# The gated layer as seven products of half matrices, ALiBi's factor moved into V, and exponentials of 1024 columns

### Which function is being tuned?

```python
xn = layernorm(x)                               # x: 4 x 4096 x 1024
q, k, v = heads(xn@Wq+bq), heads(xn@Wk+bk), heads(xn@Wv+bv)     # 16 heads of 64
scores = q @ k.T / 8 + slope[h] * (key_pos - query_pos)
attn = softmax(scores) @ v                      # a term in query_pos alone drops out of softmax
a = attn @ Wo + bo
h = silu(xn @ w1.T * s1) * (xn @ w2.T * s2)     # 4096 wide: "the gated layer"
h = gelu(h @ h1.T * s3)                         # exact gelu, 4096 x 4096
h = gelu(h @ h2.T * s4)                         # 4096 x 4096
out = x + a + h @ w3.T * s5
```

### Which lines change?

Three things are changed. The gated layer is computed on half matrices: for each pair of weight blocks (half the hidden units each) and each pair of 512-token blocks there are seven products of 4 x 128 rows, some of them made of sums of weight halves (by GpSimd) or of sums of the activations (by VectorE). Each "fill" is now one such product for w1 (bank 6, ahead) and for w2 (bank 7, behind), four matmuls each; VectorE moves or adds every product into sums in SBUF, and tanh reads those. There are 224 gated fills, 6 batches without one, and then the output projection. ALiBi's factor exp(slope x position) is put into V and its column of ones, by VectorE as it evicts V, so that the exponentials need no bias by tile and take two tiles, 1024 columns, in one instruction; the ring of four score banks becomes two pairs. The weights of the gated layer are loaded once and not twice, the output projection has 20 result tiles and not 8, and the stage behind attention starts from the same places with its operands in the other set of tiles.

The diff, cut: lines that are taken away stand in the kernel above, and only those added, with their surroundings, are shown.

```diff
+def tiles(P):
+    return [(kt, s) for kt in range(PK0[P], NKT) for s in (0, 1) if kt >= KT0[2 * P + s]]
+BATCHES = []
+for _g, (_qc, _P) in enumerate(GROUPS):
+    _t = tiles(_P)
+    for _i in range(0, len(_t), 4):
+        BATCHES.append((_g, [_t[_i + _k:_i + min(_k + 2, 4)] for _k in (0, 2) if _i + _k < len(_t)]))
...
+NG, NIDLE, NWO = 224, 6, 22
+FILL = [("gated", f // 7, f % 7) for f in range(NG)] + [("none", 0, 0)] * NIDLE + [("wo", k, 0) for k in range(NWO)]
+assert len(FILL) == NB
+RES = {1: (0, 0), 4: (0, 1), 5: (1, 1), 6: (1, 0)}
+DONE_OF = [(f // 7, f % 7) for f in range(NG) if f % 7 in RES]
+R_OF = {f: r for r, f in enumerate(f for f in range(NG) if f % 7 in RES)}
+NR = len(DONE_OF)
+R_TO = [sum(g % 7 in RES for g in range(f + 1)) for f in range(NG)]
...
+    def own_quarter(T, i, t):
+        return XN[:, 0, T, 4 * i:4 * i + 4, 512 * t:512 * t + 512]
+    def gate_weight(j, hf, i):
+        return WG[(2 * j + hf) % 4][:, :, 4 * i:4 * i + 4, :]
...
+        def gated(f, w, lo, hi):
+            _, n, i = FILL[f]
+            j, T = n // 2, n % 2
             if lo == 0:
+                if f:
+                    e.wait_ge(s_b[w], f)
+                else:
+                    q_evicted(Q_LAST[6 + w])
+                if i == 0 and T == 0:
+                    e.wait_ge(l_w[2 * j % 4], 16 * (2 * j // 4 + 1))
+                elif 2 <= i < 6 and T == 0:
+                    e.wait_ge(s_ws, 4 * j + {2: 2, 3: 2, 4: 4, 5: 3}[i])
+                if i in (2, 3, 5, 6) and j == 0:
+                    e.wait_ge(s_gt, 4 * T + {2: 2, 3: 3, 5: 3, 6: 4}[i])
+            weight = (gate_weight(j, 0, 1), gate_weight(j, 0, 0), XW[1], XW[0], XW[2], gate_weight(j, 1, 0),
+                      gate_weight(j, 1, 1))[i][:, w, :, :]
+            value = (own_quarter(T, 1, 0), own_quarter(T, 0, 0), TS[T]["t2"], own_quarter(T, 0, 1),
+                     own_quarter(T, 1, 1), TS[T]["t3"], TS[T]["t4"])[i]
+            for c in range(lo, hi):
+                t = e.matmul(BK[6 + w], weight[:, c, :], value[:, c, :], start=(c == 0 and i in (0, 1, 5)), stop=(c == 3),
+                             skip_group_check=True)
+            if hi == 4:
+                t.then_inc(s_f[w], 1)
...
+        def fill_before(b, h):
+            if FILL[b][0] == "gated":
+                gated(b, 0, 2 * h, 2 * h + 2)
+            elif FILL[b][0] == "wo":
+                project(FILL[b][1], 2 * h, 2 * h + 2)
+        def fill_behind(b):
+            if FILL[b][0] == "gated":
+                gated(b, 1, 0, 4)
+            elif FILL[b][0] == "wo":
+                project(FILL[b][1], 4, 8)
+        def scores(b):
+            g, slots = BATCHES[b]
+            qc, P = GROUPS[g]
+            if OPENS[b]:
+                q_evicted(g)
+            for u, slot in enumerate(slots, U0[b]):
+                m = M_OF[u]
+                if m >= 2:
+                    e.wait_ge(s_exp, m - 1)
+                elif m == 1:
+                    q_evicted(Q_LAST[3])
+                for k, (kt, s) in enumerate(slot):
+                    ko = KOFF[P] + (kt - PK0[P]) * 128
+                    t = e.matmul(PS2[m % 2][:, 512 * k:512 * k + 512], K[64 * s:64 * s + 64, ko:ko + 128],
+                                 Q[64 * s:64 * s + 64, qc, P, :], start=True, stop=True, tile_position=(64 * s, 0))
+                t.then_inc(s_qk, 1)
+        def values(b, k):
+            g, slots = BATCHES[b]
+            qc, P = GROUPS[g]
+            if k >= len(slots):
+                return
+            u = U0[b] + k
+            e.wait_ge(s_exp, M_OF[u] + 1)
+            for c, (kt, s) in enumerate(slots[k]):
                 first = kt == KT0[2 * P + s]
                 if first and g:
                     e.wait_ge((s_ca, s_cb)[s], g)
                 elif first:
+                    q_evicted(Q_LAST[4 + s])
                 vo = VOFF[kt] + (P - P0[kt]) * 130 + 65 * s
                 for qb in range(4):
+                    t = e.matmul(side_bank(s)[:, qb, :], eT[u % 4][:, 512 * c + 128 * qb:512 * c + 128 * qb + 128],
...
+                fill_before(b, 0)
+            if b:
+                values(b - 1, 1)
             if b - 1 in G_DONE:
                 transposed(G_DONE[b - 1])
             if b < NB:
+                fill_before(b, 1)
...
+        def gate(f):
+            r = R_OF[f]
+            _, n, i = FILL[f]
+            hid, _ = hid_tc(r)
+            e.wait_ge(s_b[0], f + 1)
+            if r >= 2:
+                e.wait_ge(s_ho, r - 1)
+            e.activation(TH[r % 2][:, :], {1: SX, 4: SZ, 5: SX, 6: SY}[i][0][:, :], AF.Tanh, bias=0.0,
+                         scale=ws[:, hid:hid + 1]).then_inc(s_th, 1)
...
+                for u, slot in enumerate(BATCHES[b][1], U0[b]):
+                    w = 512 * len(slot)
+                    e.wait_ge(s_qk, u + 1)
+                    e.activation(eT[u % 4][:, 0:w], PS2[M_OF[u] % 2][:, 0:w], AF.Exp, scale=0.125).then_inc(s_exp, 1)
             if b - 1 in G_DONE:
                 context(G_DONE[b - 1])
...
+        def evict_values(n):
+            _, kt, pa, pb = UNITS[n]
+            vo, m = VOFF[kt] + (pa - P0[kt]) * 130, 2 * (pb - pa)
+            e.wait_ge(s_u, n + 1)
+            e.tensor_tensor(V[:, vo:vo + m * 65].rearrange("p (m c) -> p m c", c=65)[:, :, 0:64],
+                            BK[unit_bank(n)][:, 0:m * 64].rearrange("p (m r) -> p m r", r=64),
+                            factors[:, 2 * pa:2 * pb, kt].unsqueeze(2).to_broadcast([128, m, 64]), ALU.mult
+                            ).then_inc(s_uv, 1)
...
+        def gated_sum(T, k):
+            x11, x12, x21, x22 = [own_quarter(T, i, t) for i, t in ((0, 0), (0, 1), (1, 0), (1, 1))]
+            ts = TS[T]
+            if k:
+                e.wait_ge(s_gt, 4 * T + min(k, 2))
+            if k == 0:
+                e.tensor_tensor(ts["t3"][:, :, :], x22, x12, ALU.subtract).then_inc(s_gt, 1)
+            elif k == 1:
+                e.tensor_tensor(ts["t2"][:, :, :], ts["t3"][:, :, :], x11, ALU.add).then_inc(s_gt, 1)
+            elif k == 2:
+                e.tensor_tensor(x12, x12, x11, ALU.subtract).then_inc(s_gt, 1)
             else:
+                e.tensor_tensor(ts["t4"][:, :, :], x21, ts["t2"][:, :, :], ALU.subtract).then_inc(s_gt, 1)
+        def take(f, w):
+            _, n, i = FILL[f]
+            bank = BK[6 + w]
+            e.wait_ge(s_f[w], f + 1)
+            if i in (0, 2, 3, 4):
+                if f >= 7:
+                    e.wait_ge((s_tm, s_ho)[w], R_TO[f - 2])
+                elif i == 3:
+                    e.wait_ge((s_tm, s_ho)[w], 1)
+                e.tensor_copy({0: SX, 2: SY, 3: SX, 4: SZ}[i][w][:, :], bank).then_inc(s_b[w], 1)
+            else:
+                s = {1: SX, 5: SX, 6: SY}[i][w][:, :]
+                e.wait_ge(s_b[w], f - {1: 0, 5: 1, 6: 3}[i])
+                e.tensor_tensor(s, s, bank, ALU.add).then_inc(s_b[w], 1)
+        def finish(f):
+            r = R_OF[f]
+            hid, _ = hid_tc(r)
+            sums = {1: SX, 4: SZ, 5: SX, 6: SY}[f % 7]
+            th = TH[r % 2][:, :]
+            e.wait_ge(s_th, r + 1)
+            e.scalar_tensor_tensor(th, th, 1.0, sums[0][:, :], ALU.add, ALU.mult).then_inc(s_tm, 1)
+            e.wait_ge(s_tm, r + 1)
+            e.wait_ge(s_b[1], f + 1)
+            if r >= NHO:
+                e.wait_ge(l_ho[r % NHO], 16 * HO_CNT[r - NHO])
+            e.scalar_tensor_tensor(HO[r % NHO][:, :], sums[1][:, :], ws[:, 32 + hid:33 + hid], th,
+                                   ALU.mult, ALU.mult).then_inc(s_ho, 1)
...
+        e.wait_ge(s_q, 32)
+        gated_sum(0, 0)
+        gated_sum(0, 1)
+        for b in range(NB + 1):
+            if b and FILL[b - 1][0] == "gated":
+                take(b - 1, 1)
+            elif b and FILL[b - 1][0] == "wo":
+                projected(FILL[b - 1][1])
+            if b - 2 in R_OF:
+                finish(b - 2)
+            if b in G_DONE:
+                normalised(G_DONE[b])
+            if b < NG:
+                take(b, 0)
+            if b < 6:
+                gated_sum((b + 2) // 4, (b + 2) % 4)
+            if b >= SUM0:
+                operand_sums(0, b - SUM0)
+        for k in range(NWO, 32):
+            projected(k)
...
+        def load_half(q):
+            j, hf = q // 2, q % 2
+            e.dma_start(WG[q % 4][:, :, :, :], w12[j + 16 * hf]).then_inc(l_w[q % 4], 16)
+        def weight_sums(j):
+            w11, w12_, w21, w22 = [gate_weight(j, hf, i) for hf, i in ((0, 0), (0, 1), (1, 0), (1, 1))]
+            e.wait_ge(l_w[2 * j % 4], 16 * (2 * j // 4 + 1))
+            e.wait_ge(l_w[(2 * j + 1) % 4], 16 * ((2 * j + 1) // 4 + 1))
+            if j:
+                e.wait_ge(s_f[0], 7 * (2 * j - 1) + 4)
+                e.wait_ge(s_f[1], 7 * (2 * j - 1) + 4)
+            e.tensor_tensor(XW[0][:, :, :, :], w21, w22, ALU.add).then_inc(s_ws, 1)
+            e.wait_ge(s_ws, 4 * j + 1)
+            e.tensor_tensor(XW[1][:, :, :, :], XW[0][:, :, :, :], w11, ALU.subtract).then_inc(s_ws, 1)
```

(146 more changed lines are left out.)

308 lines of the change are left out of this document (96 added, 212 removed).

### What did one profiled run look like?

How to read it: one execution, slowest core, us unless ns; L and a number is a source line. 1 busy time by engine, 2 the same in 40 slices (tenths; PEclk the granted TensorE clock), 3 DMA queues, 4 the chain that set the end, 5 groups by cost and what they waited for, 6 DMA issues and landing times.

```text
span 2832.9 us, 58751 instructions; the slowest of 8 cores (2815.5 to 2832.9 us)
## 1 busy us (share of the span) xinstructions
PE 2766.2 (98%) x20367; PEld 1658.0 (59%) x20516; DVE 1444.1 (51%) x2666; ACT 1291.2 (46%) x2312; POOL 338.4 (12%) x555
## 2 busy tenths in 40 slices
PE   6999998989999999999999999999999999999999
PEld 3544444444444446666666666666666666666666
DVE  5522222222232356666566666666666766666664
ACT  4538887878889843333233223233332223233231
POOL 3310001001001011111111011111110011111101
PEclk9999999999999999999999999999999999999999
DMA  8597787896644578777877887778777888788765
GB/s 187 141 157 109 106 111 82 99 97 85 89 74 70 103 139 147 132 129 125 132 130 126 225 155 128 127 130 131 123 132 205 168 133 132 126 134 133 125 136 107
DMA packets 133164, 362.53 MB, mean 128 GB/s; under 512 B 30800, under 2 KB 53456, under 8 KB 132304
## 3 DMA queue, kind: packets, MB, share of 16 engines
q0 software_dynamic: 77184, 262.18, 61.8%
q1 hardware_dynamic: 53392, 85.42, 11.5%
q10 hardware_dynamic: 2304, 11.17, 1.2%
HBM read 564.24 MB, written 56.62 MB: 219 GB/s over the span
## 4 chain that ended last, share of the span: by engine, by line
PE 93%; DMA 2%; issue 2%; ACT 1%; DVE 1%; another core or an unknown queue 0%; POOL 0%; DVEq 0%; POOLq 0%; ACTq 0%; SPq 0%
PE PS L521 62%; PE PS L422 16%; PE PS L437 5%; PE PS L453 4%; PE PS L400 2%; PE PS L419 2%; PE PS L381 1%; PE PS L371 1%; DMA out<-AC 1%; DMA Wk<-Wk 1%; DMA xin<-xk 1%; ACT eT L591 1%; ACT Q L580 0%; PE PS L462 0%; DVE st L661 0%
## 5 line engine op out<-in xcount | busy, mean ns | idle before, releaser
L610 ACT ACTIVATE ROW<-ROW,cv 128x342 f32<-128x342 f32 (+1 forms) x384 | 222.8, 580 | 950.2 <-DVE ROW L813 950.2
L591 ACT ACTIVATE eT<-PS,p 128x512 bf16<-128x512 f32 x972 | 593.4, 695 | 106.3 <-PE PS L437 103.6
L422 PE MATMUL PS<-XN,W 128*128 128x512 bf16 x1927 | 541.6, 383 | 13.3 <-issue 3.8
L521 PE MATMUL PS<-Bh,W 128*128 128x342 bf16 (+1 forms) x2688 | 402.9, 308 | 0.0
L521 PE MATMUL PS<-Ah,W 128*128 128x342 bf16 (+1 forms) x2496 | 374.2, 308 | 0.0
L521 PEld LDWEIGHTS PS<-Bh,W 128*128 128x128 bf16 x2688 | 261.3, 97 | 132.0
L521 PEld LDWEIGHTS PS<-Ah,W 128*128 128x128 bf16 x2496 | 242.7, 97 | 122.5
L727 DVE SCALAR_TENSOR_TENSOR TH<-TH,PS 128x512 f32<-128x512 f32 x128 | 87.8, 686 | 396.7 <-ACT TH L571 396.7
L521 PE MATMUL PS<-Bt,X 128*128 128x342 bf16 (+1 forms) x1792 | 280.1, 308 | 0.0
L521 PE MATMUL PS<-Bt,W 128*128 128x342 bf16 (+1 forms) x1792 | 280.1, 308 | 0.0
L453 PEld LDWEIGHTS PS<-V,eT 128*128 128x128 bf16 x3888 | 191.6, 98 | 130.3 <-issue 7.5
(11 more groups left out here) (89 smaller groups left out, 2481.1 us busy)
## 6 DMA issues: line engine op xcount, KB each, us to landing
W<-h2sl POOLq DMA_DIRECT2D x192, 512.0 KB, 6.7
W<-h1sl POOLq DMA_DIRECT2D x156, 512.0 KB, 6.7
W<-w POOLq DMA_DIRECT2D x64, 512.0 KB, 9.8
W<-w_d SPq DMA_DIRECT2D x48, 512.0 KB, 6.2
xin<-xk SPq DMA_DIRECT2D x32, 512.0 KB, 6.0
W<-h_d SPq DMA_DIRECT2D x24, 512.0 KB, 7.0
w_d<-w3sl POOLq DMA_DIRECT2D x8, 1024.0 KB, 18.6
out<-AC POOLq DMA_DIRECT2D x32, 256.0 KB, 5.2
```

What stands on the lines that cost most here:

```text
L422: t = e.matmul(bank, W12[j % NW12][:, 0 if kind == "w1" else 1, i, :], own(i, tc), start=(i == 0), stop=(i == 7))
L521: m = e.matmul(bank[:, 0:n], W[r][:, c, :], ops[PRODUCTS[r]][:, c, 0:n], start=(c == 0), stop=(c == 15))
L591: e.activation(eT[(n + k) % 8][:, :], BK[RING[M_OF[n + k] % 4]], AF.Exp, bias=p2[:, h * 32 + kt:h * 32 + kt + 1], scale=0.125).then_inc(s_ ...
L610: e.activation(R_[:, 0:n], R_[:, 0:n], AF.Gelu, bias=0.0, scale=cv[:, c0:c0 + 1]).then_inc(s_ac, 1)
```

### How fast was the old version?

| | |
|---|---|
| measured, median of 3 (lowest to highest) | 2830.52 us (2826.92 to 2834.61) |
| the profiled execution | 2834.44 us, span 2832.9 us |
| spans of the 8 cores | 2815.5 to 2832.9 us |
| PE (TensorE matmul) busy | 2766.2 us, 98% |
| DVE (VectorE) busy | 1444.1 us, 51% |
| ACT (ScalarE) busy | 1291.2 us, 46% |
| POOL (GpSimd) busy | 338.4 us, 12% |
| chain that ended last | PE 93%, DMA 2%, issue 2%, ACT 1%, DVE 1% |

### What did the forecast say?

It took TensorE to bound the attention stage: 2830 - 56 (matmuls) - 8 (fewer waits) + 10 (late banks, batches without a fill, V's eviction) = 2776 us, with 2772 us put as likeliest for shared slack; range 2748 to 2802 us.

### What happened to the run time?

Change in run time: +0.54%.

| | before | after |
|---|---|---|
| measured, median (lowest of the runs) | 2830.44 us (2826.92) | 2845.65 us (2842.03) |
| ratio of after to before, 95% interval | | 1.0054, 1.0044 to 1.0065 |
| the profiled execution, its slowest core's span | 2832.9 us | 2840.4 us |
| spans of the 8 cores | 2815.5 to 2832.9 us | 2825.9 to 2840.4 us |
| VectorE busy | 1444.1 us | 1772.5 us |

The forecast was 2772 us.

A forecast was written before the change was run, and what follows sets the result against it.

The forecast's parts named there:

- 256 matmuls of 512 columns fewer: Gated layer in the attention stage: 1792 matmuls in place of 2048, at 0.219 us each, take 56 us off TensorE's path.
- The last stage: The stage after attention: claimed to stay as it is, at 1769 us.
- The wait of 5.9 us for a result tile: TensorE's wait in the attention stage: twenty result tiles should remove most of its 5.9 us.
- The exponentials: ScalarE in the attention stage: fewer, longer exponentials relieve it of part of 593 us, a doubled one paying its fixed part once.
- The way to the slower side that was named: Attention stage: tighter coupling of TensorE, ScalarE and VectorE loses 0.3 us in each of 252 batches, 76 us; slower's chance 0.03.
- late banks at group ends: Attention stage: VectorE, busy over 70% but not the bound, empties banks late where normalisation is added; 5 us.
- 2.2 us of work in a batch of 3.1 us: VectorE's moves, sums and finishing instructions in the gated layer: about 15.2 us for seven batches, 2.2 us of each.
- the 5 to 10 us that the prediction took off for fewer waits: Attention stage: more result tiles and fewer, longer exponentials on ScalarE save 5 to 10 us of waits.
- The prediction had 2 us for it: First stage: V's eviction on VectorE adds about 2 us.

### Why was the prediction wrong?

**The main cause.** The change does take some 54 us of matmuls from TensorE. But TensorE's waits in the gated stage rose from 18.1 to 60.1 us on the average of the eight cores, the whole rise lies in its waits for VectorE (5.5 us before, 51.5 us after), most of them for PSUM banks that VectorE empties, and the first stage ends 3.8 us later. With three hindrances of VectorE removed together (GpSimd's weight sums made small, the weight copies cut in quarters, V evicted by ScalarE without the ALiBi factor) the kernel took 2799.6 us, against 2832.7 us for the kernel before and 2843.8 us for the changed one on the same occasion. It leaves work out, so it shows the cause and is no time of a complete kernel. With VectorE's steps for the gated layer cut to a quarter of their columns, and nothing else lifted, the kernel came to 0.9859 of the time before, where the changed one is at 1.0054 (measured on another occasion).

**What was right.** 256 matmuls of 512 columns fewer at 0.216 to 0.219 us are 55 to 56 us. With a fixed cost for each kind of matmul, taken from undisturbed stretches, the streams of the slowest cores in the two traces differ by 54 us, an estimate. The last stage stayed at 1769.4 us. The wait of 5.9 us for a result tile of the output projection vanished. The exponentials fell from 593.4 to 472.3 us, and two pairs of score banks in place of four single ones cost TensorE 2.7 us. The way to the slower side that was named, a tighter coupling of the three engines at 0.3 us a batch or 76 us in all, gave 2848 us and the measurement 2845.7. Much of that closeness is luck: the waits rose by 42 us and not 76, they came in three places and not in every batch, the score banks that it blamed too cost 2.7 us, and the rest lies in the clock and in the first stage. It was given a chance of only 0.03.

**The step that failed** is that VectorE "is busy over 70% but not the bound. I count 5 us for late banks at group ends": TensorE's waits for VectorE rose by 46 us. It priced VectorE by its busy share, 2.2 us of work in a batch of 3.1 us (2.86 us in an undisturbed stretch). In a chain in which TensorE may write a bank only when VectorE has emptied it, the slack is not the idle share but the time by which one step may come late, and that is small here: a step of VectorE drawn out by 1.8 us made TensorE wait up to 2.1 us. Of the 5 to 10 us that the prediction took off for fewer waits, only the 5.9 us wait for a result tile of the output projection went; ScalarE's shorter work relieved nothing: TensorE's waits for ScalarE were 7.5 us before and 8.2 us after, on the average of the eight cores. Three things use up VectorE's slack:

1. *VectorE behind GpSimd.* The prediction did not count GpSimd's new sums at all. They take some 2.1 us each, four to a pair of weight blocks. VectorE's finishing steps read two tensors from SBUF now, where one was read from PSUM before. When the first of them starts behind a running sum it takes 2.47 us and not 0.68, and TensorE then waits up to 2.1 us. Thirteen or fourteen finishing steps were drawn out so on each core, by 18 to 22 us in all, and the waits of TensorE behind them came to 21.6 us on average. With the sums made small the longest such step took 685 ns and the wait was at most 4.2 us; the ratio to the kernel before was 0.9977 in place of 1.0054, 0.77% less, but on different occasions and with hardly a change in the time itself, as the waits for result tiles grew to 23.7 us. The Trainium skill's page "SBUF — State Buffer", section "Who interferes with whom", says that a VectorE instruction with two SBUF inputs contends with a GpSimd instruction that reads SBUF, and that the later one blocks until the first is through. By that rule the trace agrees: 2.47 us against 0.68, while VectorE's sums with one input in PSUM took at most 689 ns.
2. *Result tiles held by late stores.* The prediction passed over the ring of result tiles, the SBUF tiles from which the gated result is stored, which went from six to three. A small store that was issued in a weight copy took up to 16.2 us on the slowest core, and VectorE waited 3.5 to 14.3 us for tiles, depending on the core. In the kernel before the longest store took 21.8 us or more on each of the seven cores whose landings the trace has, and VectorE waited for none: the stores did not get later, the ring got too short for them. That is read from the two traces; a ring of six in the changed kernel was not tried. With the copies moved out of this stage the longest store took 10.7 us on the slowest core, no core waited, and the stage took 822 to 828 us in place of 829 to 839. As the time is that of the slowest core, the worst core's waits count. The copies land after 27.9 us where they took 18.6, and each is now issued with four blocks as its outermost dimension. The Trainium skill's page "DMA: Bandwidth & Descriptors", section "Why a DMA increments its semaphore by 16 and not by 1", says that a transfer is spread over the largest number of up to 16 engines that divides that dimension on both of its sides. That would put each copy on four, and no run here shows the engines.
3. *VectorE in the first stage.* Forty-one evictions of V at 582 ns came to an engine that already does statistics and scaling. The prediction had 2 us for it; on average it was 3.8 us. With V evicted by ScalarE the Q products started at 164.3 us, as before the change.

**The sum again.** For the mean core's gated stage: 54 us fewer matmuls, 42 us more in waits that the trace shows. The rest to the observed 3.5 us more is about 15 us. Two things that the waits do not show make it up, and both sizes are estimates. The first is TensorE's clock. It was at its lower level for 26.0 us of the stage, where it was for 9.8 us before; each fall on the slowest core came with a wait of 2.0 to 7.6 us, and there matmuls of 512 columns stand 0.43 us apart and not 0.216. As it waited for about 2 of these 26 us, and for under 1 of the 9.8, the work was slowed by some 7 us. The second lies in the way the waits are written down: a matmul's record runs some 0.17 us past the moment at which the next could start, so each of the 107 waits on the slowest core (32 before) can be up to 0.17 us longer than shown, at most 13 us more than before in all. Neither was tested by itself, but the clock follows the waits: with the three hindrances removed it was at the lower level for 6.4 us.

**What stays open.** In the kernel with the three edits TensorE still waits 32.8 us, 10.1 of them on VectorE at group ends where normalisation comes in; this is part of the remaining distance to 2772 us. Why stores landed later on the first occasion (up to 23.1 us in the kernel with small sums alone, on its slowest core), and so why it showed waits of 23.7 us for result tiles, was not found.

### What carries over to other kernels?

When a change moves work from the engine that bounds a stage to one that seems to have room, don't compare busy shares: follow one buffer around (written, emptied, free again) and ask how late each step may come, in us, and which long operation of any other engine or queue can delay it by that much. Look at where operands lie after the change: the same VectorE instruction with its second input moved from PSUM to SBUF became sensitive to GpSimd. And when a ring of buffers is shortened, compare its depth in us with the longest transfer that its stores can be caught behind. A wait of some us can cost more than its length, as TensorE's clock may be at half of its rate behind it.

### What did the runs show that was not expected?

The same VectorE instruction on the same shapes took 0.68 or 2.47 us, and only the maximum and the mean by tile (1163 ns against 680) gave it away; the median on that tile stayed at 684 ns.

Small stores of 85 KB, with a median of 7.0 us at most to land, took up to 16.2 us beside a 1 MB copy between DRAM tensors. In the kernel before they took up to 30.4 us and no engine waited, with a ring of six tiles. In the kernel with all three edits the same bytes in four issues of 256 KB landed after 6.9 us each, and no core had more than 2.5 us of waits for a result tile.

The last stage looked as if it had room, with the DMA engines 78% busy. Fourteen copies of 1 MB put into it, with twelve loads moved back to the full-width weights, cost 83.8 us of TensorE's waits on the slowest core, and the granted clock, 1.00 at that place in the changed kernel, was 0.87 from 1050 to 1300 us.
